# Decoder layer with routed experts: W2's first low halves on GpSimd, and a new order of the first expert tiles

**Profiler page.** How to read it: one execution, slowest core, us unless ns; L and a number is a source line. 1 busy time by engine, 2 the same in 40 slices (tenths; PEclk the granted TensorE clock), 3 DMA queues, 4 the chain that set the end, 5 groups by cost and what they waited for, 6 DMA issues and landing times.

```text
span 373.6 us, 8102 instructions
## 1 busy us (share of the span) xinstructions
PE 340.9 (91%) x2649; PEld 254.4 (68%) x2650; DVE 247.2 (66%) x736; ACT 149.1 (40%) x184; POOL 126.8 (34%) x185
## 2 busy tenths in 40 slices
PE   6999987999999999999999999968869999999980
PEld 5765646777456786566776565766658899899970
DVE  3573337777648679547679566889985576766781
ACT  2253541254465244546144556253052343333420
POOL 2054320212336521334630333820124334343443
PEclk9998998999999999999999999999989999999996
DMA  7973901101000311000110000770202222212000
GB/s 244 362 285 109 264 5 56 58 8 51 2 3 1 112 56 56 0 0 0 57 56 0 0 0 0 259 249 14 62 16 74 71 72 68 71 56 78 20 22 0
DMA packets 22938, 27.23 MB, mean 73 GB/s; under 512 B 1953, under 2 KB 19772, under 8 KB 22917
## 3 DMA queue, kind: packets, MB, share of 16 engines
q1 hardware_dynamic: 20996, 22.60, 19.3%
q0 software_dynamic: 1920, 4.35, 3.3%
HBM read 19.64 MB, written 8.22 MB: 75 GB/s over the span
## 4 chain that ended last, share of the span: by engine, by line
PE 78%; DVE 12%; issue 3%; ACT 2%; DMA 1%; POOL 1%; SPq 0%; DVEq 0%; ACTq 0%; POOLq 0%
PE bank L692 20%; PE s_banks L764 11%; PE bank L781 10%; PE s_banks L897 8%; PE bank L925 8%; PE s_banks L811 4%; PE bank L836 4%; PE bank L669 3%; PE bank L913 2%; PE bank L684 2%; PE bank L790 2%; ACT at_space L519 2%; PE s_banks L907 1%; DMA work<-in_x 1%; DVE at_space L1300 1%
## 5 line engine op out<-in xcount | busy, mean ns | idle before, releaser
L519 ACT ACTIVATE at_space<-s_banks 128x2048 f32<-128x2048 f32 x40 | 75.2, 1880 | 85.9 <-PE s_banks L764 85.9
L385 POOL TENSOR_SCALAR_AFFINE_SELECT at_space<-at_space 128x512 f32<-128x512 f32 (+1 forms) x56 | 38.5, 703 | 112.0 <-ACT at_space L519 112.0
L764 PE MATMUL s_banks<-work 32*128 32x128 f32 (+3 forms) x512 | 46.2, 464 | 2.9 <-ACT at_space L519 2.9
L482 POOL DMA_INDIRECT out<-tok,put x23 | 23.6, 1026 | 44.8 <-DVE tok L1600 43.9
L781 PE MATMUL bank<-at_space,work 128*32 128x128 f32 (+3 forms) x512 | 37.8, 436 | 0.0
L764 PEld LDWEIGHTS s_banks<-work 32*128 32x128 f32 x512 | 22.6, 186 | 18.7 <-ACT at_space L519 7.3
L396 POOL TENSOR_TENSOR rstd<-ve,half 128x2 f32<-128x2 f32 x16 | 12.9, 805 | 46.1 <-DVE ve L1239 46.1
L781 PEld LDWEIGHTS bank<-at_space,work 128*32 128x32 f32 x512 | 14.5, 109 | 20.2 <-issue 17.7
L596 ACT ACTIVATE tok<-s_banks 128x512 f32<-128x512 f32 x23 | 13.7, 598 | 28.1 <-PE s_banks L907 28.1
L448 POOL DMA_INDIRECT x_rows<-xr,slot_i x16 | 16.7, 1044 | 14.9 <-DVE slot_i L1360 10.7
L897 PE MATMUL s_banks<-w_hi,w_xqk_hi 128*128 x46 | 20.5, 446 | 0.3 <-DVE w_xqk_lo L1306 0.3
(11 more groups left out here) (248 smaller groups left out, 833.3 us busy)
## 6 DMA issues: line engine op xcount, KB each, us to landing
work<-in_x SPq DMA_DIRECT2D x8, 512.0 KB, 3.4
w_lo<-in_L_ffn_W SPq DMA_DIRECT2D x1, 4096.0 KB, 17.3
at_space<-in_L_ffn_W SPq DMA_DIRECT2D x4, 1024.0 KB, 10.5
at_space<-x_rows SPq DMA_DIRECT2D x23, 129.0 KB, 2.0
x_rows<-xr SPq DMA_DIRECT2D x1, 2838.0 KB, 12.7
work<-in_ctx SPq DMA_DIRECT2D x4, 512.0 KB, 3.5
out<-tok,put POOLq DMA_INDIRECT x23, 2.5
at_space<-in_L_attn_Wq SPq DMA_DIRECT2D x1, 256.0 KB, 2.8
```

What stands on the lines that cost most here:

```text
L385: ins = nc.gpsimd.affine_select(out=diag, in_=diag, compare_op=ALU.is_ge, fill=zero, base=0, pattern=[[0, diag.shape[1]], [1, P]], channel ...
L482: nc.gpsimd.indirect_dma_start(out=out_rows, out_offset=bass.IndirectOffsetOnAxis(ap=put[:, buf:buf + 1].bitcast(U32), axis=0), in_=res[bu ...
L519: nc.scalar.activation(at[:, unit % 5 * STRIPS:(unit % 5 + 1) * STRIPS, :], s_space[:], ACT.Square, scale=float(F) ** -0.5).then_inc(s_tak ...
L764: last = nc.tensor.matmul(s_bank[a][:, col:col + L - j * P], k_all[rows, chunk, j * P:(j + 1) * P], q_of[parity][rows, chunk, j * P:L], st ...
```

**Starting point.**

| | us |
|---|---|
| median of 3 runs | 373.56 (373.14 to 373.80) |
| the profiled execution, its time | 375.45 |
| span of its trace | 373.6 |

**Reference program.**

```python
x = layernorm(x + attn(x, Wq, Wk, Wv, Wo))              # 16 heads, squared causal scores
x = layernorm(x + xattn(x, ctx, ctx, WK, WV, WQ))       # one causal softmax head
x = layernorm(x + ffn(x, ...))                          # top-1 of 8 experts

def ffn(x):                                             # 2048 tokens, E=8, C=256, H=512
    logits = (x @ w_red) @ normalised(wg).T
    gates = softmax(logits); scores = max(gates); idx = argmax(gates)
    h = gelu(x @ W1[idx] + b1[idx])                     # exact gelu
    return (h @ W2[idx] + b2[idx]) * scores
```

**Modification.** The low halves of experts 0, 1 and 2 go from VectorE to GpSimd, after GpSimd has made the deviations of the first norm of the last batch; VectorE keeps five and takes 3 to 7 in other places. ScalarE does the gelus of tiles 0 and 1 ahead of an exponential on a dummy value, tile 2's rounding and the gates' exponential. TensorE closes the `up` products of tiles 0 and 1 with their biases ahead of the logits, makes `hidden_T` of tile 0 ahead of `rank`, and `tile_T` of tile 4 and `up` of tile 3 ahead of the first `down`. VectorE takes tile 3's transpose and tile 0's hidden halves ahead of `bookkeeping`, and `hidden_T` uses its two banks in swapped order.

```diff
--- before.py
+++ after.py
@@ -68,6 +68,7 @@
     HI = 2 * CK
     W2_LOADS = 4
     LINKS = 44
+    ON_POOL = 3
     TAIL = 3
     S_PER, S_BANKS = UNITS + TT, 4
     assert G_PER % G_BANKS == 0 and STRIPS == TT == S_BANKS and GROUPS == 2 * CK
@@ -468,6 +469,11 @@
                 sorted_rows(i)
 
             power(2 * ROUNDS)
+            pool.wait_ge(x1_ready, 4 * B)
+            for e in range(ON_POOL):
+                pool.wait_ge(w2_rounded, e + 1)
+                nc.gpsimd.tensor_tensor(w2_lo[:, e], w2_lo[:, e].bitcast(F32), w2_hi[:, e].bitcast(F32),
+                                        ALU.subtract).then_inc(w2_halved, 1)
             power(2 * ROUNDS + 1)
 
             sorted_rows(ROUNDS)
@@ -598,7 +604,7 @@
             def hidden_T(i, c):
 
                 act.wait_ge(hT_full, i * XG + c + 1)
-                nc.scalar.activation(hT[c % 2][0], banks[4 + c % 2][:].rearrange("p (k t) -> p k t", k=HK),
+                nc.scalar.activation(hT[c % 2][0], banks[5 - c % 2][:].rearrange("p (k t) -> p k t", k=HK),
                                      ACT.Copy).then_inc(hT_rounded, 1)
 
             def tile_T(i, c):
@@ -609,10 +615,11 @@
 
             tile_T(0, 0)
             tile_T(0, 1)
+            gelu(0, 0)
+            gelu(0, 1)
+            nc.scalar.activation(copied_once[:], of_parity[:, 0:1], ACT.Exp)
             tile_T(0, 2)
             gates(ROUNDS)
-            gelu(0, 0)
-            gelu(0, 1)
             def step(i, c, left=SORTED):
 
                 hidden_T(i, c)
@@ -910,7 +917,7 @@
             def hidden_T(i, c):
                 pe.wait_ge(h_act, i * XG + c + 1)
                 for k in range(HK):
-                    last = nc.tensor.transpose(banks[4 + c % 2][:, k * P:(k + 1) * P], act_h[c % 2][:, k * P:(k + 1) * P], ident[:])
+                    last = nc.tensor.transpose(banks[5 - c % 2][:, k * P:(k + 1) * P], act_h[c % 2][:, k * P:(k + 1) * P], ident[:])
                 last.then_inc(hT_full, 1)
 
             def down(i, c, known):
@@ -1083,27 +1090,27 @@
             known = {}
             up_products(0, 0, known)
             rows_done = rows_T(ROUNDS, 1)
-            up_products(0, 1, known)
-            bank = logits(rows_done)
             pe.wait_ge(ones_ready, 1)
             pe.wait_ge(b1_back, 16)
             up(0, 0, known, (2,), products=False)
+            up_products(0, 1, known)
             up(0, 1, known, (3,), products=False)
+            bank = logits(rows_done)
             logits_T(ROUNDS, bank)
             tile_T(0, 2)
+            hidden_T(0, 0)
             rank(ROUNDS, bank)
-            pe.wait_ge(g_empty, g.value(g.at))
-            hidden_T(0, 0)
             tile_T(0, 3)
             up(0, 2, known, (4,))
+            pe.wait_ge(g_empty, g.value(g.at))
             hidden_T(0, 1)
+            tile_T(0, 4)
+            up(0, 3, known)
             pe.wait_ge(experts_known, 1)
             list_by(av_bank, 0, page_e[:, 0:1]).then_inc(listed, 1)
             pe.wait_ge(b2_back, 16)
             pe.wait_ge(w2_halved, E)
             down(0, 0, known)
-            tile_T(0, 4)
-            up(0, 3, known)
             hidden_T(0, 2)
             pe.wait_ge(routed, 1)
             down(0, 1, known)
@@ -1411,6 +1418,11 @@
                 nc.vector.tensor_copy(tile_e[0:1, 0:EARLY], bank[0:1, 32:32 + EARLY]).then_inc(g_empty, 1)
                 dve.wait_ge(g_empty, g.value(g.at))
                 nc.vector.memset(place[:, 0:1], 0.0).then_inc(ordered, 1)
+
+            def hidden_T(i, c):
+                dve.wait_ge(hT_rounded, i * XG + c + 1)
+                nc.vector.tensor_tensor(hT[c % 2][1], banks[5 - c % 2][:].rearrange("p (k t) -> p k t", k=HK),
+                                        hT[c % 2][0].bitcast(F32), ALU.subtract).then_inc(hT_ready, 1)
 
             def last_list():
 
@@ -1538,18 +1550,16 @@
             normalised(x1, 2 * ROUNDS, 1, x1_ready)
             cross_scores([0])
             order_pages()
+            columns(1)
             cross_scores([1])
-            columns(1)
-            low_halves([0])
             cross_scores([2])
             probs_T(0)
-            low_halves([1])
             cross_scores([3])
             cross_out(0, more=False)
             first_lists()
             probs_T(1)
             variance(0)
-            low_halves([2, 3])
+            low_halves([3, 4])
             dve.wait_ge(rows_stored, ROUNDS * (16 * TT) + 16)
             rows(ROUNDS, 0)
             cross_out(1)
@@ -1558,13 +1568,14 @@
             rows(ROUNDS, 1)
             columns(0)
             columns(1)
-            low_halves([4, 5])
+            low_halves([5, 6])
             gate_copy(ROUNDS)
             logits(ROUNDS)
             tile_T(0, 2)
             gates(ROUNDS)
             slots(ROUNDS)
-            low_halves([6])
+            tile_T(0, 3)
+            hidden_T(0, 0)
             bookkeeping(more=False)
 
             tail = Jobs(TAIL * XG, chain.at, 0)
@@ -1576,11 +1587,6 @@
                     written = fixed(dve, waited, written)
                     dve.wait_ge(met, 1)
                 dve.wait_ge(dve_step, written)
-
-            def hidden_T(i, c):
-                dve.wait_ge(hT_rounded, i * XG + c + 1)
-                nc.vector.tensor_tensor(hT[c % 2][1], banks[4 + c % 2][:].rearrange("p (k t) -> p k t", k=HK),
-                                        hT[c % 2][0].bitcast(F32), ALU.subtract).then_inc(hT_ready, 1)
 
             def residual(i, c):
 
@@ -1611,8 +1617,6 @@
                     tile_T(i, c + 3)
 
             low_halves([7])
-            hidden_T(0, 0)
-            tile_T(0, 3)
             hidden_T(0, 1)
             last_list()
             tile_T(0, 4)
```

**After the run.** The kernel now needs 2.6% more time.

| | before | changed |
|---|---|---|
| median, us | 373.35 (4 runs) | 383.30 (4 runs, 382.56 to 384.23) |
| ratio | | 1.0265, 95% interval 1.024 to 1.029 |
| span of the profiled execution, us | 373.6 | 382.5 |

The account below looks back on a forecast made before the run. The prediction took VectorE to bound most of the chain from 248 to 280 us, and TensorE from the first down product to the end. 373.56 - 1.84 (TensorE work moved) + 0.5 (low clock) - 0.5 (gain left) = 371.7 us, range 369.6 to 374.4.

Parts of the forecast that it names:

- the step on the slots: Before the first down product: a 1.13 us low half gone, moved halves and 1.28 us table load cancel; perhaps 0.5 us lost.
- The step on GpSimd's hold: Beside GpSimd's three subtractions, about 7.4 us: VectorE's scaling of each maximum may be held; 0.5 us of gain left.
- slower case: GpSimd holds two or three small VectorE scalings some 2 us each, tile 3's products at low clock: about 375 us; slower 0.16.
- The step on the removed low halves: Cross scores: two low halves of 1.13 us leave, one on the chain, and second columns copy sooner: up to 1.4 us.
- The step on tile 3's products: Tile 4's transpose and tile 3's up products, moved into TensorE's waits before the first down product, take 1.84 us off.
- The sum: Whole kernel: 373.56 - 1.84 + 0.5 - 0.5 = 371.7 us; faster 0.66, same 0.18, slower 0.16.

**Why the prediction was wrong.**

**The main cause.** The kernel became 10 us slower, and the larger part of that comes from GpSimd's three long subtractions, which ran over VectorE's ordering of the pages. Three VectorE instructions of one element in each partition, each with two tensor operands from SBUF, took 1.57, 2.26 and 2.26 us for 0.15, 0.16 and 0.22: each ended with a subtraction of GpSimd. TensorE stood 5.88 us behind them and did the next score products at a granted clock of 0.55, in 6.18 us for 3.44. With the subtractions started after those instructions, and nothing else altered, this stretch, from the last batch's first norm to its first variance, took 8.30 us less (5.56 us of hold and 2.74 of slower products), and the kernel 373.82 us against 373.67 for the one before. With the subtractions alone, and VectorE's other low halves moved as they require, put into the kernel before, it took 380.59 against 374.26. The smaller part of the loss is a new order of biases and logits on TensorE, told under the step on the slots.

The Trainium skill's page "SBUF — State Buffer", section "Who interferes with whom", says that a VectorE instruction with two SBUF inputs contends with a GpSimd instruction that reads SBUF, and that the ports which the two share are an exclusive lock. The traces agree: the second and third of the three stood 2.26 us each beside subtractions of 2.32 us, and with the second operand given as a per-partition scalar the three took 0.20, 0.21 and 0.28 us beside the running subtractions.

**The step on GpSimd's hold.** The prediction left 0.5 us of the gain because VectorE's small scalings might be held, and gave a slower case of 375 us by two or three of them. This is the step that failed and made the loss: where the prediction took off at most 0.9 us, the hold cost 8.30. Its slower case was too small by its own figures as well, as two or three holds of some 2 us are 4 to 6 us, and from 371.7 to 375 there are 3.3. The mechanism was near, the instructions were the wrong ones: the scaling of the maximum took 0.15 us while GpSimd worked. It did not go through the stretch for VectorE instructions with two SBUF tensors, of which three stand in a chain, each waiting for the one before. The chain made it worse: between two links GpSimd started its next subtraction, and the next link stood for all of it. Nor did it count that TensorE, idle for 5.88 us, came back at its lower clock; that was 2.74 us beside 5.56 of hold.

**The step on the removed low halves.** It gave up to 1.4 us for two low halves off the cross scores and an earlier copy. The size came out: with the subtractions started later the stretch of cross scores took 13.83 us against 15.24, 1.41 less, in one profiled execution of each.

**The step on the slots.** The slots are the places in the pages that VectorE computes for the last batch's rows. The prediction took the removed low half, the moved halves and the exponential's table load as cancelling, and had nothing for the biases. What it named did about cancel: in a kernel freed of the hold and of the new bias order, the stretch to the slots took 1.11 us more than before and the one from there to the first down product 0.90 us less. What it left out did not. From the last variance of the last batch's norm to the slots the changed kernel took 14.12 us for 10.69, since TensorE waits for bias rows that land 3.31 us after their fetch, which itself waits for that variance, and the logits stand behind the wait. About 1 us of the 3.43 is TensorE's clock behind that wait: with the same order and the subtractions started later, the stretch took 13.09 us at a granted clock of 1.00 instead of 0.88. With the biases behind the logits again, and the rest as changed, it took 11.97 us and the kernel 380.26 us, against 383.3. In that kernel the gates' exponential was late: 1.65 us from `onehot` to the gates' sum, for 0.45, as it stands behind both gelus and a 1.28 us table load.

**The step on tile 3's products.** It said that 1.84 us of TensorE ahead of the first down product come off the end, and named tile 5's fetch only as a possible loss of a part. In the changed kernel the first down product and tile 5 lie 9.34 us apart, with 1.96 us of wait for tile 5's rows, where before 9.05 us lay between them with those products inside and no wait. So the work that was moved away became a wait for rows whose scatter starts at the last slots. From the slots to tile 5 it was 12.37 us for 12.98: 0.61 us were to be had. With the products put back behind the first down product, in the kernel freed of the two losses, the time went from a ratio of 0.9996 to 1.0008 of the kernel before, a difference of 0.45 us that the intervals do not tell from none, but do tell from 1.84 us.

**The sum.** Freed of the hold (by per-partition scalars) and of the new bias order, with all the rest kept, the kernel took 373.29 us against 373.67: the rest of the change is worth nothing measurable. The scalars alone gave 375.87 us, the old bias order alone 380.26; in ratios they take back 2.1% and 0.9%, and both at once 2.7% of a loss of 2.65%. The two single shares add up to 3.0%, which their intervals do not tell from 2.7%. What is left of the earlier scores (0.69 us) and of the shorter way to the first down product (0.90 us) goes in the main to the later exponential (1.11 us) and the wait for tile 5. With the subtractions only started later, the new bias order still cost 2.40 us on the way to the slots, and 2.56 us gained elsewhere in the trace made up for it; so that kernel, too, was back at the time of the one before.

**What to carry to other kernels.**

Before work is moved to GpSimd, list the VectorE instructions that will run beside it and read two tensors from SBUF: each may stand for a whole GpSimd instruction, however small it is, and a chain of them for one each. Start the GpSimd work after the chain, or give one-column operands as per-partition scalars. And when work is pulled ahead of a wait in a full engine, look for the next thing that this engine will need: here it was data whose chain began elsewhere, at the slots, and by these traces it would take a shorter chain to the slots to end the kernel sooner, which no run here tried.

**What the runs showed of the hardware.**

An instruction of VectorE that is held stands in the profile as busy, not as waiting: three instructions of one element in each partition show 6.09 us of busy time, with less than 0.1 us between one and the next. One with a single SBUF tensor of 23 elements in each partition was held too (0.78 us for 0.24, ending with a subtraction), while one-element ones beside the same subtraction took 0.15 to 0.28 us. The same section of the Trainium skill's page "SBUF — State Buffer" names `tensor_scalar` among the operations that can enter a mode which takes both ports, and so contend, when their operands meet the conditions of that mode; the trace agrees for the one of 23 elements.
